# Row maximum of attention scores from the high halves of q and k in projected layout, two heads at once on 32-row tiles

**Profiler page.** The page is one execution under the profiler, slowest core; times in us unless marked ns, Lnnn a source line. Parts: engine busy times, 40 slices in busy tenths (PEclk is TensorE's granted clock), DMA queues, the critical chain, the costliest instruction groups (busy, mean ns, idle before and its releaser), DMA issues. The chain is left out here.

```text
span 3770.0 us, 83400 instructions
## 1 busy us (share of the span) xinstructions
PE 3661.8 (97%) x27722; PEld 3213.4 (85%) x27722; DVE 2948.0 (78%) x5634; ACT 2194.9 (58%) x4106; POOL 1952.2 (52%) x1622
## 2 busy tenths in 40 slices
PE   6999999999999999999999999996999999999999
PEld 6899899998999989999899998985777777777777
DVE  5888888888888888888888888876666666766664
ACT  3666666666666666666666666664444444444443
POOL 2666656666566665666656666561323323233232
PEclk9999999999999999999999999997999999999999
DMA  7676776767767677676776767752212212112121
GB/s 218 162 199 178 195 192 176 198 178 195 192 176 198 177 195 193 176 196 179 195 194 176 196 178 194 194 134 81 67 45 67 63 48 67 49 62 67 45 67 45
DMA packets 415525, 547.17 MB, mean 145 GB/s; under 512 B 30833, under 2 KB 264433, under 8 KB 415474
## 3 DMA queue, kind: packets, MB, share of 16 engines
q1 hardware_dynamic: 415474, 546.51, 53.4%
HBM read 342.96 MB, written 201.33 MB: 144 GB/s over the span
## 5 line engine op out<-in xcount | busy, mean ns | idle before, releaser
L332 POOL TENSOR_TENSOR probs_lo<-probs,probs_hi 128x512 f16<-128x512 f32 x1008 | 1184.6, 1175 | 883.9 <-ACT probs L384 883.9
L377 ACT ACTIVATE probs_hi<-bank 128x512 f16<-128x512 f32 x1024 | 612.0, 598 | 567.1 <-PE bank L707 553.6
L384 ACT ACTIVATE probs<-bank 128x512 f32<-128x512 f32 x1024 | 612.7, 598 | 159.0 <-POOL probs_lo L332 153.0
L594 DVE TENSOR_REDUCE row_max<-bank 128x2 f32<-128x512 f32 x1024 | 675.0, 679 | 24.6 <-PE bank L722 20.5
L1021 POOL TENSOR_TENSOR tanh_r<-tanh_r,y_sb 128x512 f32<-128x512 f32 x128 | 201.6, 1584 | 599.4 <-DVE tanh_r L1140 594.9
L706 PE MATMUL bank<-v_sb,probs_hi 128*128 128x97 bf16 x4096 | 496.1, 211 | 11.5 <-DVE o_sum L541 6.0
L722 PE MATMUL bank<-k_stack,q_stack 96*128 96x256 f32 x2048 | 472.4, 313 | 32.3 <-issue 13.9
L707 PE MATMUL bank<-v_sb,probs_lo 128*128 128x97 bf16 x4096 | 484.5, 208 | 0.0
L686 PE MATMUL bank<-q_stack,k_stack 98*128 98x256 f32 x2048 | 419.7, 287 | 4.6 <-DMA q_stack<-max_row 3.3
L706 PEld LDWEIGHTS bank<-v_sb,probs_hi 128*128 128x128 f16 x4096 | 344.5, 98 | 69.7 <-POOL probs_lo L332 16.5
L686 PEld LDWEIGHTS bank<-q_stack,k_stack 98*128 98x128 f32 x2048 | 341.1, 192 | 41.7 <-issue 3.6
(11 more groups left out here) (127 smaller groups left out, 9817.5 us busy)
## 6 DMA issues: line engine op xcount, KB each, us to landing
parts_dram<-parts SPq DMA_DIRECT2D x256, 512.0 KB, 6.1
k_stack<-parts_dram SPq DMA_DIRECT2D x384, 256.0 KB, 5.5
q_stack<-parts_dram SPq DMA_DIRECT2D x384, 256.0 KB, 5.0
x_sb<-in_x SPq DMA_DIRECT2D x128, 256.0 KB, 6.6
ctx_raw<-in_ctx_t SPq DMA_DIRECT2D x64, 512.0 KB, 6.2
res<-in_x SPq DMA_DIRECT2D x128, 256.0 KB, 2.7
x_dram<-res SPq DMA_DIRECT2D x128, 256.0 KB, 5.5
y_sb<-x_dram SPq DMA_DIRECT2D x128, 256.0 KB, 2.8
```

Source lines behind the costliest of these rows:

```text
L332: nc.gpsimd.tensor_tensor(probs_lo[u % 2][:, :, :], probs[:, :, :], probs_hi[u % 2][:, :, :], ALU.subtract).then_inc(probs_lo_ready, 1)
L377: nc.scalar.activation(probs_hi[u % 2][:, :, :].rearrange("p a t -> p (a t)"), st_bank[u % 2][:, :], ACT.Exp, scale=SCALE)
L384: nc.scalar.activation(probs[:, :, :].rearrange("p a t -> p (a t)"), st_bank[u % 2][:, :], ACT.Exp, scale=SCALE).then_inc(probs_ready, 1)
L594: nc.vector.tensor_reduce(row_max[:, u, :], s_bank[u % 2][:, :].rearrange("p (j t) -> p j t", j=T), AX.X, ALU.max).then_inc(max_ready, 1)
```

**Timings so far.**

| | before |
|---|---|
| median time of 3 runs | 3780.16 us (3771.67 to 3781.61) |
| span of the profiled execution | 3770.0 us |
| PE busy | 3661.8 us (97%) |
| PEld busy | 3213.4 us (85%) |
| DVE busy | 2948.0 us (78%) |
| ACT busy | 2194.9 us (58%) |
| POOL busy | 1952.2 us (52%) |

**Computes.**

```python
Q = query @ Wq.T + bq          # query: layernorm(x); key, value: ctx
K = key @ Wk.T + bk
V = value @ Wv.T + bv
energy = jnp.einsum('bhqd,bhkd->bhqk', Q, K) / sqrt(32)
attn = softmax(energy, axis=-1)
x = x + tanh(g_xattn) * (einsum('bhqk,bhkd->bhqd', attn, V) @ Wo.T + bo)
x = x + tanh(g_ffn) * channel_mix(layernorm(x))
```

**Change tried.**

`scores` takes the row maximum from the high halves alone. It reads `parts_q` and `parts_k` in the layout of the projection (4 heads on 128 partitions), so each matmul contracts 32 rows; the matmuls of two heads alternate, each head in a PSUM bank of its own, and one reduction reads both banks (`s_pair`). There is one such pair of banks. `parts` becomes `parts_q` and two `parts_k`; `k_stack` has one buffer, and each half of it is filled when the transposed scores of the sequence before have read that half. The pairs of heads go into slots 1, 2, 4, 5, 7, 8, 10 and 11.

```diff
-        parts = sb("parts", [P, C, 2, S], F32R)
+        parts_k = [sb(f"parts_k{i}", [P, C, 2, S], F32R) for i in range(2)]
+        parts_q = sb("parts_q", [P, C, 2, S], F32R)
-        k_stack = [sb("k_stack0", [P, H, S], F32R), k_stack_odd]
+        k_stack = sb("k_stack", [P, H, S], F32R)
...
-        SCORE_SLOTS = (0, 1, 2, 2, 1, 2, 1, 2, 1, 2, 1, 1)
-        FIRST_SCORE_SLOTS = (0, 0, 0, 0, 2, 2, 2, 2, 2, 2, 2, 2)
+        HP2 = H // 2
+        SCORE_SLOTS = (1, 2, 4, 5, 7, 8, 10, 11)
...
+            def stack_k(b, n, pair):
+                if n >= 1:
+                    sp.wait_ge(st_psum, H * (b - 1) + (pair + 1) * HP)
+                sp.wait_ge(k_saved[pair], DMA_INC * (b + 1))
+                stack(b, n, pair, 0, k_stack, (0, 1, 0), k_stacked[pair])
...
-            def maximum(b, n, u):
-                dve.wait_ge(s_psum, H * b + u + 1)
-                if n > 0 and u == 0:
+            def maximum(b, n, p):
+                dve.wait_ge(s_psum, HP2 * b + p + 1)
+                if n > 0 and p == 0:
                     dve.wait_ge(max_psum, b)
-                nc.vector.tensor_reduce(row_max[:, u, :], s_bank[u % 2][:, :].rearrange("p (j t) -> p j t", j=T),
+                nc.vector.tensor_reduce(row_max[:, 2 * p:2 * p + 2, :],
+                                        s_pair[:, :, :].rearrange("p u (j t) -> p u j t", j=T),
                                         AX.X, ALU.max).then_inc(max_ready, 1)
...
             def scores_t(b, n, u):
+                if u % HP == 0:
+                    pe.wait_ge(k_stacked[u // HP], STACK * (b + 1))
+                    pe.wait_ge(q_stacked[u // HP][n % 2], STACK // 2 * (b + 2 - n % 2))
...
-                if n > 0 or u >= 2:
-                    pe.wait_ge(max_ready, H * b + u - 1)
+                if n > 0 or p >= 1:
+                    pe.wait_ge(max_ready, HP2 * b + p)
+                c = 2 * p // HC
                 for j in range(T):
-                    last = nc.tensor.matmul(s_bank[u % 2][:, j * S:(j + 1) * S],
-                                            q_stack[n % 2][0:KROWS, u, j * P:(j + 1) * P],
-                                            k_stack[n % 2][0:KROWS, u, :], start=True, stop=True)
+                    for i in range(2):
+                        rows = slice((2 * p + i) % HC * HD, (2 * p + i) % HC * HD + HD)
+                        last = nc.tensor.matmul(s_bank[i][:, j * S:(j + 1) * S],
+                                                parts_q[rows, c, 0, j * P:(j + 1) * P],
+                                                parts_k[n % 2][rows, c, 0, :], start=True, stop=True)
                 last.then_inc(s_psum, 1)
```

More of the change, by code:

```diff
@@ L31, with attention_pass @@
 BF16 = mybir.dt.bfloat16
-def attention_pass(nc, psum, w_hi, w_lo, eye_sb, minus_half, mix_weights, x, ctx_t, g, wq_t, bq, wk_t, bk, wv_t, bv,
+def attention_pass(nc, psum, s_banks, w_hi, w_lo, eye_sb, minus_half, mix_weights, x, ctx_t, g, wq_t, bq, wk_t, bk, wv_t, bv,
                    wo_t, bo, eye, parts_dram, x1):
@@ L71, in attention_pass @@
         raw = over("kqvo")
-        k_stack_odd = sb("k_stack1", [P, H, S], F32R)
+        parts_k = [sb(f"parts_k{i}", [P, C, 2, S], F32R) for i in range(2)]
         q_stack_odd = sb("q_stack1", [P, H, S], F32R)
@@ L109, in attention_pass @@
         acc = psum[0:2]
+        s_pair = s_banks
         s_bank = psum[2:4]
@@ L150, in attention_pass @@
         k_stacked = [sem(f"k_stacked{i}") for i in range(PAIRS)]
-        q_stacked = [sem(f"q_stacked{i}") for i in range(PAIRS)]
+        q_stacked = [[sem(f"q_stacked{i}_{par}") for par in range(2)] for i in range(PAIRS)]
         v_psum = sem("v_psum")
@@ L175, in attention_pass @@
         x1_out = [sem(f"x1_out{j}") for j in range(T)]
-        SCORE_SLOTS = (0, 1, 2, 2, 1, 2, 1, 2, 1, 2, 1, 1)
-        FIRST_SCORE_SLOTS = (0, 0, 0, 0, 2, 2, 2, 2, 2, 2, 2, 2)
-        assert sum(SCORE_SLOTS) == H and sum(FIRST_SCORE_SLOTS) == H
+        HP2 = H // 2
+        SCORE_SLOTS = (1, 2, 4, 5, 7, 8, 10, 11)
+        assert len(SCORE_SLOTS) == HP2
         FIRST_STEADY = 4
@@ L211, in scored @@
         def scored(n, k):
-            slots = FIRST_SCORE_SLOTS if n == 1 else SCORE_SLOTS
-            return range(sum(slots[:k]), sum(slots[:k + 1])) if has(n - 1) and k < len(slots) else range(0)
+            return SCORE_SLOTS.index(k) if has(n - 1) and k in SCORE_SLOTS else None
         def o_chunk(n, c):
@@ L222, in _, with save @@
         def _(sp):
-            def save(b, n, pair, which, ready, saved):
+            def save(b, n, pair, which, parts, ready, saved):
                 sp.wait_ge(ready, 2 * b + pair + 1)
@@ L229, in save, with save_k, save_q, stack @@
                 sp.dma_start(dst[:, cs, :], parts[:, cs, :, :].rearrange("p c a t -> p c (a t)").bitcast(F32)).then_inc(saved[pair], DMA_INC)
[L231 to L235, removed]
+            def save_k(b, n, pair):
+                if n >= 2:
+                    sp.wait_ge(k_stacked[pair], STACK * (b - 1))
+                save(b, n, pair, 0, parts_k[n % 2], k_lo_ready, k_saved)
+            def save_q(b, n, pair):
+                save(b, n, pair, 1, parts_q, q_lo_ready, q_saved)
+            def stack(b, n, pair, which, dst, order, stacked):
                 hs = slice(HP * pair, HP * pair + HP)
@@ L238, in stack @@
                     src = parts_dram[which, n % 2, :, part, :].rearrange("(h p) t -> p h t", p=HD)
[L239 to L247, removed]
+                    sp.dma_start(dst[HD * i:HD * i + HD, hs, :].bitcast(F32), src[:, hs, :])\
+                        .then_inc(stacked, DMA_INC)
+            def stack_k(b, n, pair):
[3 more added lines that the diff above has]
+                stack(b, n, pair, 0, k_stack, (0, 1, 0), k_stacked[pair])
             def stack_q(b, n, pair):
-                stack(b, n, pair, 1, q_stack, (0, 0, 1), q_saved, q_stacked)
+                if n == 1 and pair == 0:
+                    sp.wait_ge(w_lo_ready["o"], 1)
+                sp.wait_ge(q_saved[pair], DMA_INC * (b + 1))
+                stack(b, n, pair, 1, q_stack[n % 2], (0, 0, 1), q_stacked[pair][n % 2])
             def stack_maxima(b, n):
@@ L264, in step @@
                     store(s - 4, 1)
+                if has(n - 2):
+                    stack_k(s - 2, n - 2, 1)
                 if has(n - 1):
-                    stack_k(s - 1, n - 1, 1, has(n - 4))
                     stack_q(s - 1, n - 1, 1)
@@ L278, in step @@
                 if has(n):
-                    save(s, n, 0, 0, k_lo_ready, k_saved)
-                    save(s, n, 1, 0, k_lo_ready, k_saved)
+                    save_k(s, n, 0)
+                    save_k(s, n, 1)
                 if has(n - 3):
@@ L287, in step @@
                         sp.dma_start(res[j][:, :], x[s - 3, j * P:(j + 1) * P, :]).then_inc(res_in[j], DMA_INC)
+                if has(n - 1):
+                    stack_k(s - 1, n - 1, 0)
                 if has(n):
-                    stack_k(s, n, 0, has(n - 3) and has(n - 1))
-                    save(s, n, 0, 1, q_lo_ready, q_saved)
+                    save_q(s, n, 0)
                 if has(n - 1):
@@ L295, in step @@
                     stack_q(s, n, 0)
-                    save(s, n, 1, 1, q_lo_ready, q_saved)
+                    save_q(s, n, 1)
                 if has(n - 3):
@@ L350, in step @@
                     pool.wait_ge(w_lo_ready["q"], 1)
-                    for i, stack in enumerate(k_stack):
-                        nc.gpsimd.memset(stack[MROW:SROWS, :, :].bitcast(F32), -1.0).then_inc(minus_rows, 1)
-                        pool.wait_ge(minus_rows, i + 1)
+                    nc.gpsimd.memset(k_stack[MROW:SROWS, :, :].bitcast(F32), -1.0).then_inc(minus_rows, 1)
+                    pool.wait_ge(minus_rows, 1)
                 for k in range(H):
@@ L392, in transposed_hi, with projected_hi @@
                                      ACT.Copy).then_inc(xt_hi, 1)
-            def projected_hi(b, n, pair, bias, bank, done, ready):
+            def projected_hi(b, n, pair, parts, bias, bank, done, ready):
                 act.wait_ge(done, 2 * b + pair + 1)
@@ L397, in projected_hi @@
                     act.wait_ge(biases_in, 3 * DMA_INC)
-                if done is q_psum:
-                    act.wait_ge(k_saved[pair], DMA_INC * (b + 1))
-                elif n > 0:
+                if done is q_psum and n > 0:
                     act.wait_ge(q_saved[pair], DMA_INC * b)
+                elif done is k_psum and n >= 2:
+                    act.wait_ge(k_saved[pair], DMA_INC * (b - 1))
+                elif n == 0 and pair == 0:
+                    act.wait_ge(w_lo_ready["k"], 1)
+                    act.wait_ge(w_lo_ready["q"], 1)
                 for c in range(2 * pair, 2 * pair + 2):
@@ L432, in step @@
                     if k in (2, 4) and has(n):
-                        projected_hi(s, n, k // 2 - 1, bk_sb, acc[k // 2 - 1], k_psum, k_hi_ready)
```

(56 more changed lines are left out.)

**Forecast.** TensorE was taken to bound the attention part. 164 us won by overlap, less 102 for split changes and 19 for the single buffer, gave about 43 us less: 3735 us, range 3640 to 3815.

**Outcome.** New time over old: 1.0036, so close to no change.

The changed kernel takes 3789.66 us (median of 5 runs, 3786.06 to 3790.84), the kernel before in the same comparison 3772.46 us. The ratio is 1.0036, with a 95% interval of 1.0023 to 1.0048: a little slower, 17 us.

A forecast was written before the change was run, and what follows sets the result against it.

The forecast's parts named there:

- The gain of the overlap: TensorE's score matmuls: two heads' four 32-row matmuls in overlapping couples take 0.34 us instead of 0.66, 164 us less in all.
- The changes of the split: TensorE, twice per pair of heads: switching the array's split costs an estimated 0.1 us each time, 102 us in all.
- The prediction's way to the other side: On TensorE: array empties fully at both ends, nothing gained, single buffer holds it 1 us a step: about 3845 us; slower: 0.32.
- The single pair of banks: With one buffer, TensorE's next pair waits for the maximum around the eighth slot: 0.3 us a step, 64 steps, 19 us.
- the stacks (q and k read back from DRAM per head) lie off the path: Key stack filled by halves and kept once stays off TensorE's path; no term in the sum.

**Why the prediction was wrong.**

The prediction was 3735 us, 43 us less, as the sum of 164 us won by the overlap of two heads' matmuls, 102 us lost to the changes of the array's split and 19 us to the single pair of banks. Measured were 3789.66 us, 17 us more. The time lies in the range given (3640 to 3815 us), but on the other side of the kernel before.

The main cause: going over to the split array and back costs more than the overlap saves. Each pass (the four 32-row score matmuls of two heads; there are 8 passes in the step of a sequence) pays about 0.34 us that do not depend on its matmuls. With 4 passes a step in place of 8, and as many matmuls (half of the heads left out, the others done twice), the kernel took 3708.37 us, 81 us less. A pass costs 0.57 us: 0.23 us of streaming, which a run with every score matmul done twice confirms (0.22 us for four more), and the fixed 0.34. Over all 128 rows, without the split, the same four matmuls cost 0.49 us where they wait for nothing. The split so loses 0.08 us a pass behind the 97-column products of the weighted values (5 passes a step), and about 0.16 behind transposes (3 passes): 0.88 us a step, 56 us in 64 steps. Most of it is hidden, because two waits of the kernel before, 0.76 us a step, are absent in the kernel after (below).

- *The gain of the overlap, put at 164 us, was mis-sized.* It counted two heads before as 0.66 us, from two entries of 0.1 us each behind the 97-column products. But the first projection behind such products pays that entry too: where no scores stand between, the second one starts 0.22 us behind the last 97-column matmul's start, rather than the 0.16 of the two matmuls' pace alone (0.04 and 0.12). Unsplit, four score matmuls add 0.49 us, so the overlap saves 0.26 us a pair, about 133 us for 512 pairs.
- *The changes of the split, put at 102 us, were mis-sized.* 0.1 us for each was an estimate between nothing and the 0.16 us by which a matmul outlasts the next one's start. The fixed 0.34 us are 0.17 us a change on average, 174 us in all: the gap ahead of the pass and, behind it, weights that do not load ahead of their matmul. The three passes a step behind transposes pay some 15 us more. The prediction's way to the other side was an array that empties fully at both ends, so that nothing is gained, and banks that hold TensorE 1 us a step. The first of the two is what came, at this price; the second did not. The Trainium skill (TensorEngine Tiling (Array Packing), Key Properties) says that changing the tiling mode drains TensorE, and that tiles load weights and multiply in parallel. The runs agree with the second: four matmuls more in a pass cost 0.24 us split, and four cost 0.49 us unsplit. They fit the first, without showing an empty array: the pass starts 0.14 us behind the last 97-column matmul's start, against 0.03 us unsplit.
- *The single pair of banks, put at 19 us, was about right here*: two passes a step wait 0.085 us each, 11 us, one of them behind the eighth slot's reduction, where the wait was forecast. But it also caps what else could be won. With 128-row matmuls in the same single pair of banks the wait grew to 0.83 us a step, and the kernel took 3769.69 us; with 128-row matmuls in two alternating banks it took 3722.79 us.
- *That the stacks (q and k read back from DRAM per head) lie off the path was right for the kernel after, but they lay on it before, a gain that the sum put at nothing.* The first scores of the kernel before waited 0.61 us a step for them, 39 us in all. With 128-row matmuls in two banks and the same single key stack this wait was gone, and the kernel ran 52 us faster than the kernel before. In the kernel after a wait for GpSimd of 0.20 us a step is absent too (the transposed scores take 0.15 us less), but it was there again in that run of 52 us less, so it is not a gain of the change. The absent waits are why the loss by the split shows as 17 us only, and that the time fell in the range is luck: without the 39 us it would be near 3830 us (an estimate from these numbers).

By the step: 0.88 us for the split and 0.17 for the banks, less 0.61 for the stacks and 0.15 at the transposed scores, make 0.29 us; the step grew by 39.51 - 39.28 = 0.23 us, so the account is good to about 0.1 us a step.

**What to carry to other kernels.**

Price a row-tiled group of matmuls by the pass: a fixed cost for entering and leaving the split, plus the overlapped stream. Here 0.34 us stand against 0.065 us saved on each matmul, (0.49 - 0.23)/4, so four matmuls lose, and six or so should break even (an estimate from these numbers, behind 97-column products; no complete kernel was run that way). Before crediting a saving, subtract what the neighbours pay anyway when the work is gone, and when an engine gets faster look for the buffer at which it will wait next; and read the waits of the old order too, since what a change removes by the way (here a load through memory, 0.61 us a step or 39 us) can be its real gain.

**What the runs showed of the hardware that was not expected.**

The entry into the split costs more behind the transposes (0.20 us from the last one's start to the pass) than behind the 97-column products (0.14 us), while unsplit both are 0.03 us. Why it does was not tried. In spite of these gaps TensorE counted as busy 399.70 us of 400, more than in the faster run with unsplit pairs (396.45 of 400): the modelled ends cover gaps of this size, and only starts show them.
